# Reordering VectorE, the sync queue and the FFN chunks around an NF4 dequantisation that runs beside attention

**Profile.** One profiled execution on the slowest core, in us unless ns is written; L12 is line 12 of the kernel. 1 busy time (PEld: TensorE's weight loads), 2 busy tenths in 40 slices (PEclk: granted clock), 3 DMA queues, 4 the chain that ended last, 5 costly groups with the idle time before them and its releaser, 6 DMA issues.

```text
span 1729.2 us, 26675 instructions
## 1 busy us (share of the span) xinstructions
PE 1622.4 (94%) x7864; PEld 1364.1 (79%) x7864; DVE 1103.0 (64%) x1992; ACT 650.3 (38%) x1815; POOL 804.5 (47%) x1234
## 2 busy tenths in 40 slices
PE   9989999999999999889999999989799999999999
PEld 8877888777787888777787877778678787888887
DVE  5675666667666777766675666657744766856233
ACT  3544445454444545444444454444431110111110
POOL 4644455454445545444455545444304655755010
PEclk9999999999999999999999999999999999999999
DMA  5544434344454444444443444442311121210102
GB/s 189 160 136 131 162 120 138 127 138 139 135 161 122 139 131 139 134 133 139 149 140 118 135 139 138 137 147 92 109 37 40 52 64 33 85 58 21 37 0 97
DMA packets 182162, 194.67 MB, mean 113 GB/s; under 512 B 20192, under 2 KB 147168, under 8 KB 178016
## 3 DMA queue, kind: packets, MB, share of 16 engines
q1 hardware_dynamic: 172896, 178.33, 31.6%
q10 hardware_dynamic: 9216, 15.73, 3.7%
HBM read 121.11 MB, written 57.15 MB: 103 GB/s over the span
## 4 chain that ended last, share of the span: by engine, by line
PE 30%; POOL 26%; issue 23%; DVE 10%; DMA 7%; SPq 3%; ACT 1%; POOLq 0%; ACTq 0%; DVEq 0%
PE ps_r L1144 12%; PE ps_o L1144 10%; POOL nf_line L459 9%; POOL probs L475 7%; PE ps_s L1144 6%; DMA w_ffn_dram<-nf_line 6%; POOL qkv_lo L430 4%; POOL nf_line L468 2%; SPq L289 2%; DVE nf_line L844 2%; DVE nf_line L845 2%; POOL nf_line L452 2%; DVE nf_line L851 2%; POOL nf_line L453 2%; PE ps_s L1261 1%
## 5 line engine op out<-in xcount | busy, mean ns | idle before, releaser
L1144 PE MATMUL ps_r<-xnT_hi,qkv_hi 128*128 128x512 f32 x768 | 317.9, 414 | 0.3 <-DVE xnT_lo L808 0.3
L1144 PE MATMUL ps_r<-xnT_lo,qkv_hi 128*128 128x512 f32 x768 | 312.7, 407 | 0.0
L1144 PE MATMUL ps_r<-xnT_hi,qkv_lo 128*128 128x512 f32 x768 | 310.9, 405 | 0.0
L649 ACT ACTIVATE probs<-probs,negmax 128x128 f32<-128x128 f32 x512 | 198.8, 390 | 154.2 <-DVE negmax L898 153.9
L452 POOL TENSOR_SCALAR nf_line<-nf_q 128x256 f32<-128x256 int32 x84 | 36.8, 438 | 394.0 <-DMA w_ffn_dram<-nf_line 203.1
L475 POOL TENSOR_TENSOR probs<-probs,rsum 128x512 f32<-128x512 f32 x128 | 133.3, 1043 | 185.3 <-DVE rsum L906 184.2
L1144 PE MATMUL ps_r<-wo_hi,oT_hi 128*128 128x512 f32 x512 | 205.0, 400 | 0.0
L1144 PE MATMUL ps_r<-wo_lo,oT_hi 128*128 128x512 f32 x512 | 199.5, 390 | 0.0
L1144 PE MATMUL ps_r<-wo_hi,oT_lo 128*128 128x512 f32 x512 | 199.4, 390 | 0.0
L459 POOL TENSOR_SCALAR nf_line<-nf_line 128x256 f32<-128x256 f32 x420 | 183.4, 437 | 26.3
L1144 PEld LDWEIGHTS ps_r<-xnT_hi,qkv_lo 128*128 128x128 f32 x768 | 152.6, 199 | 34.1
(11 more groups left out here) (94 smaller groups left out, 3582.3 us busy)
## 6 DMA issues: line engine op xcount, KB each, us to landing
turn_dram<-turned SPq DMA_DIRECT2D x160, 256.0 KB, 2.0
pT_lo<-turn_dram SPq DMA_DIRECT2D x512, 64.0 KB, 2.0
w_raw<-w_qkv_dram SPq DMA_DIRECT2D x15, 1536.0 KB, 6.7
w_raw<-w_o_dram SPq DMA_DIRECT2D x16, 1024.0 KB, 5.1
vshift<-vtile ACTq DMA_DIRECT2D x48, 256.0 KB, 3.5
nf_q<-codes_dram SPq DMA_DIRECT2D x84, 128.0 KB, 2.3
nf_am<-absmax_dram SPq DMA_DIRECT2D x168, 64.0 KB, 2.7
w_ffn_dram<-nf_line SPq DMA_DIRECT2D x84, 128.0 KB, 2.2
```

Of the source, the lines that this page charges most:

```text
L649: last = act.activation(probs[:, j, t, :], probs[:, j, t, :], ACT.Exp, bias=negmax[:, j % 2, t:t + 1], accum_out=rowsum[:, j, t:t + 1])
L1144: last = pe.matmul(ps, s, m, start=(a == 0), stop=(a == n - 1))
```

**Old kernel.**

- median of three runs: 1725.87 us (1724.57 to 1727.0)
- the profiled execution: 1731.1 us, span 1729.2 us
- TensorE matmul (PE) busy: 1622.4 us (94%)
- VectorE (DVE) busy: 1103.0 us (64%)
- GpSimd (POOL) busy: 804.5 us (47%)
- ScalarE (ACT) busy: 650.3 us (38%)
- mean granted TensorE clock: 0.967 of full speed
- GpSimd waiting for chunk stores: 203.1 us in 27 waits
- TensorE waiting for `pT_lo` of VectorE: 80.3 us in 31 waits
- chain that ended last, by engine: PE 30%, POOL 26%, issue 23%, DVE 10%, DMA 7%

**Task.**

```python
# x: (2, 1024, 512) f32. 32 query heads, 8 key/value heads, head size 128, window 64
h = layernorm(x)
q, k, v = h @ wq.T, h @ wk.T, h @ wv.T
s = q @ k.T / sqrt(128), masked to j <= i and i - j < 64
x = x + (softmax(s) @ v) @ wo.T
# FFN: 1792 wide; weights are NF4 codes (int32, 16 levels) with one scale per 64
Wg, Wu, Wd = (NF4_CODE[codes] * absmax for each of gate, up, down)
h = layernorm(x)
x = x + (silu(h @ Wg.T) * (h @ Wu.T)) @ Wd.T
```

**Patch.** Three orders are changed; no operation is added or left out. In VectorE's step the low part of bank 0 of the probabilities (`pT(0)`) comes ahead of the first chunk's `nf_halves`, and that of bank 1 (`pT(1)`) between `nf_halves` and `nf_scaled`. In the sync queue's step the store of the first chunk comes before the last read of turned probabilities, its next scales before the weight load, and the second chunk's store and scales stay behind the load. In the FFN VectorE takes the six chunks of a pair at the slots 0 to 5 instead of 1 to 6.

```diff
 # sync queue, step()
                 if ahead:
                     turn_write(i, c, 4)
                     turn_read(i, c, 4)
+                if nf_before:
+                    nf_store(i, c, -2)
                 turn_read(i, c, 3)
+                if nf:
+                    load_scales(i, c, 0)
                 if load is not None:
                     load()
-                for m in range(2):
-                    if nf_before:
-                        nf_store(i, c, m - 2)
-                    if nf:
-                        load_scales(i, c, m)
+                if nf_before:
+                    nf_store(i, c, -1)
+                if nf:
+                    load_scales(i, c, 1)
 # VectorE, step()
                 if ahead:
                     turn_v(i, c + 1)
                 point("keys")
-                chunk(0, nf_halves, nf_scaled)
                 pT(0)
+                chunk(0, nf_halves)
                 pT(1)
+                chunk(0, nf_scaled)
                 point("query0")
                 oT(0)
 # VectorE, FFN
                     if n:
                         inner_lo(None, p, n - 1)
-                    if 1 <= n < 1 + NF_PER_PAIR:
-                        nf_chunk(NF_ATT + NF_PER_PAIR * (p - 1) + n - 1)
+                    if n < NF_PER_PAIR:
+                        nf_chunk(NF_ATT + NF_PER_PAIR * (p - 1) + n)
```

**After the run.** Change in run time: -5.6%.

The kernel took 1630.34 us (median of four runs, 1627.92 to 1631.25) against 1726.43 us for the kernel before: 96.1 us less, a ratio of 0.9436 with a 95% interval of 0.9424 to 0.9449. The profiled execution took 1631.25 us, with a span of 1629.7 us and a mean granted TensorE clock of 0.993 of full speed (0.967 before).

The account below looks back on a forecast made before the run. TensorE was taken to set attention's pace but stand still for VectorE once a step. Gains of 75 us in attention and perhaps 5 us in the FFN led to 1645 us, between 1603 and 1698.

Parts of the forecast that it names:

- the forecast of some 4 us sooner: Attention, sync queue: a chunk's store issued ahead of the weight load should land some 4 us sooner than its 6.34 us.
- the 75 us of attention: Attention steps: expected gain from putting the low part straight behind the value turn, a bit more than half the ceiling.
- a guard of the same path: Attention: the earlier store lets GpSimd write lines before the next step's normalisations; counted inside the 75 us.
- the ceiling of 144 us: Attention: most that could be gained, 32 steps of 2.6 us standing still plus 1.9 us of slower matmuls.
- taken for 1.4 us: Attention, VectorE: first low part, even stretched to 1.4 us, ends near 733.5, about when TensorE asks.
- 1.9 us of slow matmuls: Attention, TensorE after a stop: 12 matmuls took 4.63 us where 2.72 us is usual, nearly 2 us more.
- the 5 us forecast: FFN: beginning the chunks one slot earlier returns perhaps 5 us over the four pairs.
- the rival: Attention, sync queue: last read of probabilities arrives late, stop moves to a later values product; 1 us more per step, 1758 us; slower 0.04.

**Why the direction and the size came out, and which reason did not.**

**Main cause.** Of the 96.1 us, the largest part is the store of the first chunk, moved ahead of the 1.0 or 1.5 MB weight load in the sync queue. With the sync queue's order alone the kernel took 1670.12 us, 54.9 us less. VectorE's order alone gave 22.1 us (1702.92 us), both together 82.2 us (1642.79 us), the FFN slots alone 7.1 us (1717.88 us). The pair and the FFN slots together make 89.3 us; where the other 6.8 us come from is not shown. The profiled execution of the kernel with both orders and that of the full change have the same attention code and differ there by 6.5 us (1170.2 and 1163.7 us).

**Which edit works in which step.** The steps come in pairs, counted from 0. In an even step the sync queue loads 1.5 MB of projection weights, and GpSimd then writes the lines of two chunks ahead of the normalisations of the odd step; in an odd step 1.0 MB of output weights are loaded. From the traces, steps 2 to 27, 13 of each kind, each from its first score product to that of the next step. Stops are TensorE's idle times of over 0.5 us ended by VectorE's low part of the probabilities (`pT_lo`) or GpSimd's of the projection weights (`qkv_lo`), with their number; the lag is the time from the first sum to the first normalisation in odd steps; the last column is the time at a granted clock of 0.50. All in us:

| kernel | even step, mean | odd step, mean | stops, even | stops, odd | lag, odd, mean | at 0.50 |
|---|---|---|---|---|---|---|
| before | 38.1 | 38.5 | 34.0 (13) | 34.6 (13) | 2.9 | 88.7 |
| VectorE's order alone | 35.2 | 39.7 | 12.0 (10) | 53.1 (24) | 7.0 | 30.7 |
| sync queue's order alone | 37.6 | 34.7 | 32.0 (13) | 5.0 (5) | 0.5 | 27.3 |
| store ahead of the load, behind the last read | 37.4 | 34.9 | 32.3 (13) | 8.7 (8) | 0.9 | 23.9 |
| orders as before, lines narrowed | 37.8 | 34.5 | 31.9 (13) | 1.7 (2) | 0.3 | 34.1 |
| both orders | 34.3 | 36.9 | 2.9 (2) | 24.8 (13) | 3.4 | 23.9 |
| full change | 34.4 | 36.4 | 2.9 (2) | 22.4 (12) | 3.5 | 17.1 |

The moved store cures the odd steps and leaves the even ones nearly as they were. VectorE's order cures the even steps and makes the odd ones 1.2 us longer: the first sum of the odd step is ready sooner after GpSimd could begin the lines (4.7 us against 10.6 us before, in the steps shown from either trace), the lines take as long, and the lag grows from 2.9 to 7.0 us.

**How the late store cost time.** GpSimd may write a chunk's lines only when the store of two chunks before has landed. The load and the store behind it in the sync queue, then GpSimd around the start of an odd step, then VectorE's sum, all of the kernel before (start, length, line, operation, idle time before it):

```profile
741.34 0.36 SPq L215 DMA_DIRECT2D w_raw<-w_qkv_dram  x1
741.98 0.37 SPq L259 DMA_DIRECT2D w_ffn_dram<-nf_line  x1
```

```profile
748.50 0.41 POOL L452 TENSOR_SCALAR nf_line<-nf_q 128x256 f32<-128x256 int32 x1 [12.54 <-DMA w_ffn_dram<-nf_line]
...
754.00 0.41 POOL L452 TENSOR_SCALAR nf_line<-nf_q 128x256 f32<-128x256 int32 x1
...
758.99 2.54 POOL L430 TENSOR_TENSOR qkv_lo<-w_raw,qkv_hi 128x512 fp32r<-128x512 f32 x2
761.48 1.05 POOL L475 TENSOR_TENSOR probs<-probs,rsum 128x512 f32<-128x512 f32 x1
```

```profile
758.91 0.18 DVE L906 RECIPROCAL rsum<-rowsum 128x4 f32<-128x4 f32 x1 [0.84 <-ACT probs L649]
```

GpSimd stood idle for 12.54 us until the store issued at 741.98 landed, then did two chunks and two weight splits in one piece, while the sums that the normalisation needs were ready at 759.09 and waited 2.4 us. Everything behind it, the turn, the DRAM round trip, the high and low parts, came that much later, and TensorE stopped at the values product. With the first store ahead of the load GpSimd does one chunk in its idle time, and with the old order of VectorE the lag in odd steps falls to 0.5 us. Two more runs hold this up: the store put ahead of the load but kept behind the last read gave 1668.76 us, so it is the load that it must pass (the scales moved with it, and VectorE waits for no scales in any of these traces); and with the old orders and lines over 32 of 256 columns (work left out) the kernel took 1668.12 us, although its stores were as late as ever (204.7 us of waits).

The Trainium skill, "DMA: Bandwidth & Descriptors", section "Queues, rings and completion order", says that each DMA engine takes a ring's descriptors in order, and that a transfer's completion is written only after every earlier write of that engine. By that rule a store of 128 KB behind a load of 1.5 MB must be reported late. The trace agrees. In attention of the kernel before the first store of a step landed 6.3 us after its issue behind the 1.5 MB load (median of 14), 5.0 us behind the 1.0 MB load (median of 15), and 1.9 us the one time that no load stood ahead of it. In the full change, ahead of the load, the median is 1.8 us; so the forecast of some 4 us sooner held.

**The step that failed: which edit carries the gain.** The prediction gave the 75 us of attention to VectorE's order and counted the store inside it as a guard of the same path. It had looked at one even step, where VectorE was the last link (value turn done at 732.09, low part at 737.31), and counted all 32 steps like it. For even steps that was right: with VectorE's order alone they took 35.2 us instead of 38.1. For odd steps it was wrong: there GpSimd's normalisation, late behind the lines, set the time, and VectorE's order alone left them 1.2 us longer. So that edit alone was worth 22.1 us: VectorE's turn waited 210.3 us for the normalisations instead of 123.9 us, and TensorE waited 28.4 us for the projection weights' low parts, a wait that it did not have before. The store, taken for a guard, was worth 54.9 us alone. The chain that ended last had shown GpSimd with 26% and DMA with 7% of the span, and the prediction read past it.

**The size of VectorE's part.** On top of the moved store VectorE's order gave 27.3 us, far below the ceiling of 144 us, which took every step for a step that VectorE holds up. A smaller term was mis-sized too: the low part of bank 0, taken for 1.4 us beside GpSimd's splits, took 1.67 us. VectorE in an even step of the kernel after:

```profile
687.39 0.68 DVE L867 STREAM_TRANSPOSE turned<-ps_r 128x512 f32<-128x512 f32 x1
687.99 1.67 DVE L831 TENSOR_TENSOR pT_lo<-pT_lo,pT_hi 128x512 fp32r<-128x512 f32 x1
...
692.44 0.68 DVE L831 TENSOR_TENSOR pT_lo<-pT_lo,pT_hi 128x512 fp32r<-128x512 f32 x1
```

A stop of 1.46 us stays in this step, one of only two in the 13 even steps. Of the 28.6 us in 17 waits that stay over the whole kernel most are in odd steps, where the first normalisation still comes 3.5 us behind its sum: in the step shown further up the second chunk's lines waited for a store that still stands behind the load. Whether that store, too, belongs ahead of the load was not tried. The Trainium skill, "SBUF — State Buffer", section "SBUF: two separate sides", says that VectorE operations with two SBUF inputs and those of GpSimd that read SBUF take turns for one shared pair of ports, whole instructions at a time; the trace agrees, 1.67 us beside GpSimd's subtractions and 0.68 us alone.

**What held: a stop costs more than its length.** The forecast added 1.9 us of slow matmuls to each stop. It took them from 12 products in 4.63 us behind another stop than the one that it described; behind that one, 12 products took 4.92 us where 2.72 is usual. Before, after a stop of 3.92 us, the stretch from 739 to 743 us ran at a granted clock of 0.50, that is 1.2 GHz instead of 2.4; after the change the stretch behind the 1.46 us stop ran at 1.00. The rows, of the kernel before and of the kernel after:

```profile
739.00:743.00 4.00, 4.00 (x11) 3.13 (x11) 2.63 (x6) 1.12 (x2) 0.00 (x0) 0.50 0.45 110
```

```profile
690.60:693.40 2.80, 2.80 (x15) 2.32 (x14) 2.80 (x4) 1.17 (x2) 1.64 (x2) 1.00 0.33 119
```

Not every stop is followed by the lower clock, but the sum is clear: in steps 2 to 27 the clock stood at 0.50 for 88.7 of 995.3 us before and for 17.1 of 920.8 us after. So a shortened stop can be worth more than the time it is shortened by. With VectorE's order alone TensorE's idle time in attention hardly changed (91.0 to 86.8 us), and its busy time fell by 23.8 us; in the full change 51.4 us of idle and 37.6 us of busy time went.

**What held: the FFN.** The four pairs with chunks took 71.1, 67.5, 65.7 and 66.3 us before and 65.3 us each after. That is 9.4 us, twice the 5 us forecast, since the prediction had looked at the first pair only, whose excess over the products alone was 5.8 us. The slots alone took 9.3 us from FFN and output in the trace, and the time of the kernel fell by 7.1 us.

**What did not happen: the rival.** The wait for the first chunk's result now stands ahead of the last read of probabilities, and was to make that read late, at a cost of 1 us in every step. In an even step of the kernel after, the store was issued at 694.44 and the read at 695.07, 0.63 us behind it. With VectorE's old order, putting the store behind the read instead made no difference that the runs show (1668.76 and 1670.12 us); with its new order that was not tried.

**Right for a partly wrong reason.** 1645 us was forecast and 1630 us measured. The stops and the slow stretches behind them were the right place to look, and their total set the size. The edit named as their cure was the smaller one. The total came near in part by luck: half of a ceiling that took all steps for one kind stood in for two gains, one of which the prediction had priced at nothing of its own.

**Open.** VectorE's new order lengthens the odd steps (34.7 us with the sync queue's order alone, 36.9 us with both). Whether it pays in even steps alone, and what the second store ahead of the load would give, was not measured.

**What to carry to other kernels.**

When a busy engine stops, the last link before the stop is not yet the cause: follow the chain for a whole period of the loop, and ask of each link whether it would have been ready earlier, before crediting an edit. Where the loop has two kinds of step, compare them one by one: a cure for one kind can make the other longer. A small store that frees a buffer should be issued ahead of a large load in the same queue, because the engine that waits for the buffer pays for the load as well. If two edits shorten the same stop, time each alone and by kind of step.

**What the runs showed of the hardware that was not expected.**

A 128 KB store took 6.3 us to be reported behind a 1.5 MB load in one queue and 5.0 us behind a 1.0 MB load (medians of 14 and 15), against 1.8 us ahead of the load in the full change. A VectorE subtraction of 128x512 with both inputs in SBUF took 1.67 us beside GpSimd's subtractions, 2.5 times its 0.68 us alone. Of two stops of TensorE one of 3.92 us was followed by half the granted clock (0.50), one of 1.46 us by the full clock (1.00).
